# Linear attention with tokens on the partitions, its norm by quads, and the router's statistics in its last loop

### Which function is being tuned?

```python
# x: (2, 256, 32, 32)
x = image_attention(x)
x = softplus_attention(x)            # x + gamma * (Q KV) / (Q ksum)
t = to_tokens(x)                     # (2, 1024, 256)
# linear attention on _ln_t(t), added to t
xn = layernorm(ln_t(t)) * ln_gamma + ln_beta
q, k, v = split(xn @ qkv_w.T + qkv_b)          # 8 heads of 32
q, k = elu(q) + 1, elu(k) + 1
kv, k_sum = einsum('bhnd,bhne->bhde', k, v), sum(k, axis=n)
out = einsum('bhnd,bhde->bhne', q, kv) / (einsum('bhnd,bhd->bhn', q, k_sum)[..., None] + 1e-8)
t = t + (out @ out_w.T + out_b + ln_t(t))
# router and experts work on ln_t(t); softmax attention and a nibble ALU follow
```

### What was edited?

- The softplus attention's last loop works by four tiles: one reciprocal and one product with gamma for four denominators, eight PSUM banks instead of four, and the statistics (bn_stats) of each tile right behind it.
- The linear attention's norm, transposes, copies and Q projection are interleaved by quads of tiles; the residual moves from VectorE to ScalarE, and the relu of K from GpSimd to ScalarE. Fourteen matmuls whose result nobody reads (`keep_busy`) run ahead of the first transposes.
- The context of batch 0 is made before the last two tiles of K and V. Numerator and denominator of a tile come from one product with the tokens on the partitions, with 33 columns per head; the division is per token and head, and the result is transposed and copied before the output projection.
- The last loop also makes the router's statistics.

```diff
@@ -434,13 +434,17 @@
...
-            for t in range(NT):
-                v.wait_ge(out_done, t + 1)
-                bank = ps[:, 4 + t % 4]
-                c.link(v.reciprocal(den[:, t:t + 1], bank[:, C:C + 1]))
-                c.link(v.tensor_tensor(den[:, t:t + 1], den[:, t:t + 1], gamma[:, :], ALU.mult))
-                v.scalar_tensor_tensor(out=t_tm[:, t], in0=bank[:, 0:C], scalar=den[:, t:t + 1], in1=x1t[:, t, 0:C],
-                                       op0=ALU.mult, op1=ALU.add).then_inc(out_read, 1)
+            for q in range(NT // 4):
+                four, low = slice(4 * q, 4 * q + 4), 4 * (1 - q % 2)
+                v.wait_ge(out_done, 4 * (q + 1))
+                c.link(v.reciprocal(den[:, four], ps[:, low:low + 4, C]))
+                c.link(v.tensor_scalar(den[:, four], den[:, four], gamma[:, 0:1], None, ALU.mult))
+                for t in range(4 * q, 4 * q + 4):
+                    v.scalar_tensor_tensor(out=t_tm[:, t], in0=ps[:, low + t % 4, 0:C], scalar=den[:, t:t + 1], in1=x1t[:, t, 0:C],
+                                           op0=ALU.mult, op1=ALU.add).then_inc(out_read, 1)
+                for t in range(4 * q, 4 * q + 4):
+                    v.wait_ge(out_read, t + 1)
+                    v.bn_stats(mem["bn"][:, t], t_tm[:, t])
...
-                pe.wait_ge(r_ready, 2 * (b + 1))
-                if t >= 4:
-                    pe.wait_ge(out_read, t - 3)
-                pe.matmul(ps[:, 4 + t % 4, 0:C + 1], qk[0:D1, b, (t % TPB) * P:(t % TPB + 1) * P], r[:, b],
+                pe.wait_ge(r_ready, 2 * (b + 1) if t < 4 else 2 * B)
+                if t >= 8:
+                    pe.wait_ge(out_read, t - 7)
+                pe.matmul(ps[:, (4 + t) % 8, 0:C + 1], qk[0:D1, b, (t % TPB) * P:(t % TPB + 1) * P], r[:, b],
                           start=True, stop=True).then_inc(out_done, 1)
...
+def aggregate_stats(v, c, bn, mv):
...
+def turn_quad(pe, ps, src, ident, src_ready, done, q):
+
+    for k in range(CC):
+        for t in range(4 * q, 4 * q + 4):
+            pe.wait_ge(src_ready, t + 1)
+            mm = pe.transpose(ps[:, CC * q + k, (t % 4) * P:(t % 4 + 1) * P], src[:, t, k * P:(k + 1) * P], ident[:, :])
+        mm.then_inc(done, 1)
...
-        kv = s.sb("kv", [P, B, G, P])
-        ks = s.sb("ks", [P, B, G, P])
-        den = s.sb("den", [P, 2, BANK])
-        ot = s.sb("ot", [P, G, B * N])
+        kv = s.sb("kv", [P, B, G, HW, DH + 1])
+        den = s.sb("den", [P, NT, H])
+        o_tm = s.sb("o_tm", [P, 4, C])
+        ot = s.sb("ot", [P, 2, 2, G, P])
...
-            for i in range(QUAD):
-                pool.wait_ge(ky_ready, 4 * (i + 1))
-                if i >= 2:
-                    pool.wait_ge(k_ready, i - 1)
-                pool.tensor_scalar(rk[:, i % 2], k_tm[:, 4 * i:4 * i + 4], 0.0, None, ALU.max).then_inc(rk_ready, 1)
...
-            layer_norm_stats(v, c, t_tm, bn, mv)
+            aggregate_stats(v, c, mem["bn"], mv)
...
-            for t in range(NT):
-                v.tensor_scalar(z[:, t], t_tm[:, t], r2[:, t:t + 1], shift2[:, t:t + 1], ALU.mult, ALU.add).then_inc(z_ready, 1)
-            for t in range(NT):
-                v.tensor_scalar(t_tm[:, t], t_tm[:, t], one_r1[:, t:t + 1], shift1[:, t:t + 1], ALU.mult, ALU.add)\
-                    .then_inc(res_ready, 1)
-            v.wait_ge(w_in, 96)
-            for q in range(QUAD):
+
+            def normalise(q):
+                for t in range(4 * q, 4 * q + 4):
+                    v.tensor_scalar(z[:, t], t_tm[:, t], r2[:, t:t + 1], shift2[:, t:t + 1], ALU.mult, ALU.add).then_inc(z_ready, 1)
+
+            def keep_xt(q):
                 v.wait_ge(xt_done, CC * q + 1)
                 v.tensor_scalar(xt[:, 0, q * BANK:(q + 1) * BANK], ps[:, CC * q, :], vec[:, 0, 0:1], vec[:, 0, 1:2],
                                 ALU.mult, ALU.add).then_inc(xt_dve, 1)
 
-            for i, (g, n) in enumerate(units):
+            def finish_q(i):
+                g, n = units[i]
                 v.wait_ge(q_parts, 2 * (i + 1))
                 v.scalar_tensor_tensor(out=qt[:, g, n * BANK:(n + 1) * BANK], in0=eq[:, i % 2], scalar=1.0, in1=rq[:, i % 2],
                                        op0=ALU.min, op1=ALU.add).then_inc(q_ready, 1)
+
+            normalise(0)
+            normalise(1)
+            v.wait_ge(w_in, 96)
+            keep_xt(0)
+            normalise(2)
+            keep_xt(1)
+            normalise(3)
+            keep_xt(2)
+            finish_q(0)
+            finish_q(1)
+            keep_xt(3)
+            for i in range(2, len(units)):
+                finish_q(i)
...
+            def keep_context(b):
+                for g in range(G):
+                    i = G * b + g
+                    v.wait_ge(ctx_done, i + 1)
+                    v.tensor_tensor(kv[:, b, g, :, 0:DH], ps[:, 4 + i, 0:P].rearrange("p (h e) -> p h e", e=DH),
+                                    heads[:, :].rearrange("p (h e) -> p h e", e=DH), ALU.mult).then_inc(ctx_ready, 1)
+                    v.tensor_scalar(kv[:, b, g, :, DH], heads[:, :].rearrange("p (h e) -> p h e", e=DH)[:, :, 0],
+                                    ps[:, 4 + i, P:P + 1], None, ALU.mult).then_inc(ctx_ready, 1)
+
+            def divide(i):
+                low = 2 * (i % 2)
+                o = ps[:, low:low + 2, 0:H * (DH + 1)].rearrange("p t (h e) -> p t h e", e=DH + 1)
+                mine = den[:, 2 * i:2 * i + 2]
+                v.wait_ge(o_done, 2 * (i + 1))
+                c.link(v.tensor_scalar(mine, o[:, :, :, DH], L2_EPS_NORM, None, ALU.add))
+                c.link(v.reciprocal(mine, mine))
+                if i >= 2:
+                    v.wait_ge(ot_done, 2 * (i - 1))
+                v.tensor_tensor(o_tm[:, low:low + 2].rearrange("p t (h e) -> p t h e", e=DH), o[:, :, :, 0:DH],
+                                mine.unsqueeze(3).broadcast_to([P, 2, H, DH]), ALU.mult).then_inc(o_ready, 1)
+
+            def add_out(i):
+                v.wait_ge(out_done, i + 1)
+                tv = t_tm[:, 2 * i:2 * i + 2].rearrange("p t c -> p (t c)")
+                v.tensor_tensor(tv, tv, ps[:, 6 + i % 2, :], ALU.add).then_inc(out_read, 1)
+
+            def out_stats(i):
+                v.wait_ge(out_read, i + 1)
+                for t in (2 * i, 2 * i + 1):
+                    v.bn_stats(bn[:, t], t_tm[:, t]).then_inc(bn_ready, 1)
+
+            def out_aggregate(i):
+                v.wait_ge(bn_ready, 2 * (i + 1))
+                for t in (2 * i, 2 * i + 1):
+                    v.bn_aggr(mem["mv"][:, t], bn[:, t])
...
@@ -650,21 +714,21 @@
                 v.tensor_tensor(k_tm[:, t], bank[:, 0:C], bkv[:, 0:C], ALU.add).then_inc(ky_ready, 1)
                 if t % 4 == 3 and t > 3:
                     finish_k(t // 4 - 1)
+                if t == NT - 2:
+                    keep_context(0)
+            divide(0)
             finish_k(QUAD - 1)
-            v.wait_ge(mask_ready, 1)
-            for i, (b, g) in enumerate(bg):
-                v.wait_ge(ctx_done, i + 1)
-                v.tensor_tensor(kv[:, b, g], ps[:, 4 + i, 0:P], heads[:, :], ALU.mult).then_inc(ctx_ready, 1)
-                v.tensor_scalar(ks[:, b, g], heads[:, :], ps[:, 4 + i, P:P + 1], None, ALU.mult).then_inc(ctx_ready, 1)
-            for i, (g, n) in enumerate(units):
-                v.wait_ge(den_ready, i + 1)
-                c.link(v.reciprocal(den[:, i % 2], den[:, i % 2]))
-                v.tensor_tensor(ot[:, g, n * BANK:(n + 1) * BANK], ps[:, 2 * (i % 2), :], den[:, i % 2], ALU.mult).then_inc(o_ready, 1)
+            divide(1)
+            keep_context(1)
             v.wait_ge(bo_added, NT)
-            for i in range(NT // 2):
-                v.wait_ge(out_done, i + 1)
-                tv = t_tm[:, 2 * i:2 * i + 2].rearrange("p t c -> p (t c)")
-                v.tensor_tensor(tv, tv, ps[:, 4 + i % 4, :], ALU.add).then_inc(out_read, 1)
+            for i in range(PAIRS):
+                add_out(i)
+                if i + 2 < PAIRS:
+                    divide(i + 2)
+                if i > 0:
+                    out_aggregate(i - 1)
+                out_stats(i)
+            out_aggregate(PAIRS - 1)
...
-            for i, (g, n) in enumerate(units):
...
+            def residual(tiles):
+                for t in tiles:
+                    a.wait_ge(z_ready, t + 1)
+                    a.activation(t_tm[:, t], t_tm[:, t], ACT.Identity, bias=shift1[:, t:t + 1], scale=one_r1[:, t:t + 1])\
+                        .then_inc(res_ready, 1)
+
+            keep_xt(0)
+            keep_xt(1)
+            split_q(0)
+            split_q(1)
+            keep_xt(2)
+            a.wait_ge(one_ready, 1)
+            residual(range(2))
+            for i in range(2, len(units)):
+                split_q(i)
+                if i == 2:
+                    keep_xt(3)
+                residual(range(i, i + 1))
+            residual(range(TPB, 10))
             for i in range(QUAD):
                 a.wait_ge(ky_ready, 4 * (i + 1))
```

(149 more changed lines are left out.)

### What does the profiler show before the change?

One profiled execution on the slowest core, in us unless ns is written; L12 is line 12 of the kernel. 1 busy time (PEld: TensorE's weight loads), 2 busy tenths in 40 slices (PEclk: granted clock), 3 DMA queues, 4 the chain that ended last, 5 costly groups with the idle time before them and its releaser, 6 DMA issues. The chain is left out here.

```text
span 2415.2 us, 35803 instructions
## 1 busy us (share of the span) xinstructions
PE 2058.0 (85%) x12234; PEld 1351.5 (56%) x12235; DVE 1139.6 (47%) x2058; ACT 760.9 (32%) x1432; POOL 601.4 (25%) x606
## 2 busy tenths in 40 slices
PE   7997586788799989999999998989899999852968
PEld 4543345556565756666566675655657656541743
DVE  4433766534365354553736334354455353415453
ACT  1222211034254244433434332244343343220202
POOL 0000220522133143422324231233333332135000
PEclk9998697899998999999988978799999997865979
DMA  8000001522420313233230223323103523303000
GB/s 330 0 1 6 24 0 31 159 56 54 93 75 5 86 29 70 67 82 85 70 82 27 63 75 82 88 69 71 40 10 82 127 46 92 82 8 96 1 10 35
DMA packets 94311, 151.72 MB, mean 63 GB/s; under 512 B 19664, under 2 KB 48240, under 8 KB 91952
## 3 DMA queue, kind: packets, MB, share of 16 engines
q1 hardware_dynamic: 89088, 133.72, 21.4%
q0 software_dynamic: 4912, 14.42, 1.8%
HBM read 50.57 MB, written 29.10 MB: 33 GB/s over the span
## 5 line engine op out<-in xcount | busy, mean ns | idle before, releaser
L1370 DVE TENSOR_REDUCE moe_mx<-moe_banks 128x1 f32<-128x1024 f32 x340 | 405.2, 1218 | 272.1 <-PE moe_banks L1624 268.6
L1525 ACT ACTIVATE moe_prob<-moe_banks 128x512 f32<-128x512 f32 (+1 forms) x736 | 374.0, 531 | 333.3 <-PE moe_banks L1647 315.5
L1647 PE MATMUL moe_banks<-moe_qs,moe_ks 98*128 98x256 f32 (+1 forms) x1472 | 329.5, 327 | 58.5 <-ACT moe_prob L1525 46.2
L1647 PEld LDWEIGHTS moe_banks<-moe_qs,moe_ks 98*128 98x128 f32 x1472 | 252.2, 211 | 192.6 <-ACT moe_prob L1525 110.4
L1276 POOL TENSOR_TENSOR moe_acc<-moe_prob 128x512 f32<-128x512 f32 (+1 forms) x184 | 202.6, 1124 | 512.3 <-ACT moe_prob L1525 512.3
L1624 PE MATMUL moe_banks<-moe_ks,moe_qs 96*128 96x512 f32 x680 | 270.6, 483 | 24.6 <-DVE moe_mx L1370 14.7
L1657 PE MATMUL moe_banks<-moe_prob,moe_val 128*32 128x256 f32 (+1 forms) x2944 | 231.5, 391 | 1.2
L1624 PEld LDWEIGHTS moe_banks<-moe_ks,moe_qs 96*128 96x128 f32 x680 | 119.6, 203 | 109.0 <-issue 50.3
L1399 DVE SCALAR_TENSOR_TENSOR moe_klo<-moe_banks,moe_bk,moe_khi 128x512 fp32r<-128x512 f32 x64 | 47.7, 750 | 240.1 <-ACT moe_khi L1531 239.7
L1608 PE MATMUL moe_banks<-moe_x1t,moe_w 128*128 128x256 f32 (+1 forms) x736 | 147.7, 356 | 13.7 <-ACT moe_x1t L1489 13.5
L1593 PE MATMUL moe_banks<-moe_w,moe_ht 128*128 128x256 f32 x624 | 158.1, 383 | 0.0
(11 more groups left out here) (372 smaller groups left out, 2653.7 us busy)
## 6 DMA issues: line engine op xcount, KB each, us to landing
moe_ks<-moe_khi SPq DMA_DIRECT2D x256, 128.0 KB
slots<-early_zeros SPq DMA_DIRECT2D x16, 1024.0 KB, 25.0
moe_ks<-moe_klo SPq DMA_DIRECT2D x128, 128.0 KB
moe_w<-in_moe_w SPq DMA_DIRECT2D x16, 1024.0 KB, 6.1
moe_qs<-moe_qhi SPq DMA_DIRECT2D x184, 64.0 KB, 2.0
moe_xq<-slots SPq DMA_DIRECT2D x23, 256.0 KB, 3.2
moe_qs<-moe_qlo SPq DMA_DIRECT2D x92, 64.0 KB, 2.0
slots<-moe_x POOLq DMA_DIRECT2D x23, 256.0 KB, 2.9
```

The costliest lines, as they stand in the source:

```text
L1370: v.tensor_reduce(mx[:, h % 2, t:t + 1], ps[:, 2 * t:2 * t + 2, :].rearrange("p a n -> p (a n)"), AX, ALU.max)\
L1525: a.activation(prob[:, i % 2, x, :, 0:w * P], ps[:, 4 + x % 2, :].rearrange("p (c n) -> p c n", n=QB)[:, :, 0:w * P], ACT.Exp, scale=SCALE ...
L1647: mm = pe.matmul(ps[:, 4 + x % 2, c * QB:c * QB + w * P], ks[:, HG * g + x, (2 * i + c) * P:(2 * i + c + 1) * P], qs[:, j % 2, HG * g + x, ...
```

### How fast was the old version?

| | |
|---|---|
| time, median of 3 runs | 2404.76 us (2391.46 to 2411.88) |
| profiled execution's own time | 2416.81 us |
| its span | 2415.2 us |
| mean granted TensorE clock | 0.894 |
| TensorE matmul busy | 2058.0 us (85%) |
| VectorE busy | 1139.6 us (47%) |
| ScalarE busy | 760.9 us (32%) |
| GpSimd busy | 601.4 us (25%) |

### Faster or slower?

The edit saved 1.4% of the run time.

The changed kernel took 2384.2 us against 2415.5 us (medians of 20 runs each), a ratio of 0.9864 with a 95% interval of 0.9841 to 0.9886. So 1.36% was won, 33 us of 2415 (27 to 38 by the interval). The profiled execution took 2390.9 us, its span is 2389.2 us and its mean granted clock 0.894, as in the profile before.

What follows compares the result with a forecast made beforehand. It took VectorE to hold up TensorE in linear attention and the norms beside it. Terms 3 + 6 + 13 + 3 + 12 = 37 us, taken as 34 for handoffs: 2404.8 - 34 = 2371 us, range 2354 to 2389 us.

Steps and rivals of the forecast that it cites:

- The division loop: Linear attention's tail: small reciprocals, 4 us per pair of tiles, 32 us and 2 us of drain instead of 46: 12 us off.
- allowance for handoffs: Handoffs to ScalarE counted within 4 us per pair; as they may cost more, the 37 us sum was taken as 34.
- The Q phase: Q projection by quads, residual on ScalarE: Q starts some 4 us after the first z, 13 us off.
- K, V and the contexts: K and V stay at 27.63 us; context 0 and first products ahead, last relu on ScalarE: 3 us off.
- Statistics: BN_STATS of both norms: first set behind the previous stage's divisions, 3 us off; second into the last loop, 6 us off.
- The experts: Long experts' stage: mean clock 0.894 falling about 0.02 would add 46 us, about 2416 us; slower by over 1%: 0.02.

### Why was the prediction right, and which sizes were off?

**The main cause.** The gain is what the linear attention gives up, above all in two places. Putting the tokens on the partitions cut each reciprocal from 128x512 (3.34 us) to 128x16 (0.25 us), so that VectorE no longer paces the division: with the old division put back into the changed kernel, and with it the old order of divisions and projections, it took 2401.1 us instead of 2384.2 (ratio to the kernel before 0.9945 instead of 0.9864, about 20 us, some 10 to 29 by the intervals). Interleaving the norm by quads and moving the residual to ScalarE ended TensorE's wait of 14 us for the copies: with the old order put back, the residual on VectorE and no unread matmuls ahead of the transposes, it took 2400.6 us (ratio 0.9929, about 16 us, some 7 to 25). With both put back nothing of the gain was left: 2422.9 us, ratio 1.0053.

**The time.** Forecast were 2371 us, 34 us off a median of 2404.8. Measured were 2384.2 against 2415.5, 33 us by the ratio. The kernel before ran 11 us slower in 20 runs than in the three that the forecast started from, which is why the time lies 13 us above it although the gain agrees. But the agreement of the gain is luck, two errors that cancel: ahead of the experts 46.8 us were won where the forecast's terms add up to 37, and about 14 us were lost in the experts, for which it took nothing off.

**The division loop: right mechanism, size too small.** The forecast took 4 us per pair of tiles and 2 us to drain, 34 us for the eight pairs, and so 12 us of gain. A pair took 3.07 us, and the stretch from the last context to the last addition fell from 46.0 to 24.6 us, so 21.4 us. The row of transposes (0.60), products (1.07) and projection (1.89) shows why: 3.56 us of busy time by the rows, overlapping at their ends, and the handoffs to ScalarE and VectorE are hidden behind the next pair's products. The forecast's allowance for handoffs was the mistake.

The Trainium skill says on its page "VectorE: DVE Perf Modes", section "First, the fixed hardware budget", that the reciprocal is an iterated divide. The rows agree in so far as it is dear per element: 3.34 us for the 512 elements for which the product beside it took 0.69.

**The Q phase: right mechanism, size too small.** The forecast had 13 us; the stretch from the first z to K and V fell from 38.0 to 19.5 us, 18.5 us. Q now starts 4.0 us after the first z instead of 21.2, which is 17.3 us; taking 13 left some 4 us for the transposes between Q's parts, and they take 2 x 1.04 us. They are more than paid for by the clock: the 32 matmul records of Q took 3.67 + 3.60 + 7.03 = 14.3 us instead of 16.92, and from its start to that of K and V pass 15.6 us instead of 16.8, the other 1.2 us. The granted clock from the start of the linear attention to the end of Q rose from 0.65 to 0.91.

The residual on VectorE had taken 12.93 us for 16 tiles, 0.81 each, beside GpSimd's additions, where the z of the same size took 0.33 each; on ScalarE it takes some 0.54 to 0.64 us per tile in the spaces between other work. With the old order put back it is the same again, 12.91 us beside 13.61 us of GpSimd. The Trainium skill says on "Advanced Engine Details and Errata", section "Mode Summary", that VectorE's second SBUF port is shared with GpSimd, and that GpSimd's instructions and those of VectorE that use both ports block each other. The durations agree with that; that the port is the reason no run here shows, as the residual also differs from z in writing its tile in place.

**K, V and the contexts: wrong, nothing gained.** The forecast took 3 us off for the context of batch 0 put ahead of the last two tiles and for the relu on ScalarE. The stretch from K and V to the last context took 39.5 us before and 39.9 after: from the end of K and V it fell from 11.9 to 8.7 us, but K and V, with the context of batch 0 among them, grew from 27.6 to 31.2. The last relu did get faster, but four products and the last two tiles now stand ahead of the second context on TensorE, so what was moved ahead of it is only another order of the same work. Its profit lies in the next stretch, where the first divisions are already done.

**Statistics: about right.** Forecast were 3 us for the norm's and 6 for the router's, measured 3.3 and 4.1, the second a third less. In the router the wait for ScalarE's table load (1.28 us) now stands in the open; the statistics had covered it.

**The experts: the step that failed.** The forecast took the time of the experts as given, with the clock only as a tail risk. In fact router and experts took 1807.0 us in the trace instead of 1786.8, at a granted clock of 0.90 instead of 0.91; and since the changed stretch is 46.8 us shorter in the traces and the whole 33 us (27 to 38) in the runs, about 14 us (8 to 19) are given back over many runs, too. With every piece weighted by its granted clock the stage has the same length in both, 1624.2 and 1622.0 us. So it is all clock, and no new wait.

Where this comes from was looked for in further kernels. Idle time put back does not bring the clock back: in the changed kernel, 48 us of idle TensorE put ahead of the router cost 54 us, and the same with TensorE busy cost 57 (ratios 1.0088 and 1.0099). The kernel before with TensorE's holes in linear attention filled by matmuls that nobody reads does not decide it: its clock ahead of the router rose from 0.87 to 0.93 and the experts took 1782.3 us in the trace, but over 12 runs the ratio was 1.0022 (0.9991 to 1.0054) with 4.3 us less ahead of the router, so that the rest was some 2 to 17 us slower. With both big parts undone, the old norm and Q order and the old division, the experts still took 1803.6 us and the whole 2422.9: 4 to 21 us more than the kernel before by the ratio of 12 runs, although 5.6 us fewer pass ahead of the router, so 10 to 27 us were lost elsewhere. The loss is thus more than chance, and it does not need the two parts that bring the gain. In the traces, one for each kernel, all six kernels with the rest of the change had 1791 to 1810 us, the two without it 1787 and 1782. What remains common to the six is the softplus attention's loop by fours, the statistics' new places, the order of the contexts, the relu on ScalarE and where the buffers lie. Which of them lowers the clock so much later stays open, and single traces cannot tell: the runs of one kernel alone spread over 18 to 47 us.

### What carries over to other kernels?

Divide where the denominator is small: one reciprocal per token and head, broadcast in the product, instead of one per element, was worth an extra transpose here, where the reciprocal paced the loop. Work that only a later stage needs (a residual, the next norm's statistics) belongs on an engine with room, and not ahead of the copies that TensorE waits for. Where a long TensorE-bound stage follows, forecast the local gain from the rows, and count a different granted clock in that stage as a likely term and not as a tail: here it took about 14 of 47 us.

### What was not expected of the hardware?

- The router and the experts had 1613 to 1631 us in all eight traces once weighted by the granted clock, while their length ran from 1782 to 1810 us. The spread over the runs goes with TensorE's clock, too: of the 20 runs of the changed kernel the fastest took 2363.6 us at a mean granted clock of 0.908 and the slowest 2410.7 us at 0.889.
- TensorE was granted only half of its clock, 1.2 GHz, in stretches where it was busy nearly all the time, and right behind others like them. In the trace after it was busy for 9.42 of 10 us at full clock, then for 12.79 of 13 us at 0.50, and then at full clock again. Being busy did not keep the clock up there.

```profile
1166.00:1176.00 10.00, 9.42 (x130) 6.58 (x130) 4.69 (x12) 5.14 (x14) 6.90 (x8) 1.00 0.01 2
1177.00:1190.00 13.00, 12.79 (x98) 7.42 (x98) 0.00 (x0) 3.04 (x9) 0.83 (x2) 0.50 0.00 1
1191.00:1196.00 5.00, 5.00 (x14) 2.66 (x15) 3.30 (x5) 1.49 (x3) 0.00 (x0) 1.00 0.39 94
```

- Matmuls that nobody reads did raise the clock in the stretches that they filled: in the kernel before with its holes filled the stretch from 262 to 282 us had a granted clock of 1.00 instead of 0.59, and from 338 to 385 us 0.99 instead of 0.85. The time hardly followed: VectorE set the pace in both stretches, the router started 4.3 us sooner after the last loop of softplus attention, and the whole was not faster (ratio 1.0022).
